# Folded positional weights, four heads' values in one group, and a rewritten order of work in the attention rounds

## The diff under test

In the setup, `dct` and `w_proj` are multiplied into one 40 x 192 matrix `wmel`, and `wq` and `w_pos` into columns appended to the split weights `wsp`. In a round, the mel logarithms go straight through `wmel`; the positional terms of four heads come from `hsp` and the folded columns in one group of five matmuls, twice a round; the values of four heads are computed at once; the row sums' inverses go through a transpose instead of a matmul with the identity; the copies of `vtmp` move from ScalarE to VectorE, and much of every engine's order in a round is new.

```diff
@@ setup, TensorE
-                ins = m(tps[:, p:p + 1], wpz[:, p].rearrange("d r i n -> d (r i n)"), vmu[:, p:p + 1], start=True, stop=True)
-            ins.then_inc(cq_mm, 1)
+                for k in range(2):
+                    for i in range(2):
+                        rows = slice(64 * i, 64 * i + 64)
+                        m(folded(i, k)[:, p], wqT[rows, p, k * 128:(k + 1) * 128], wpz[rows, p, 0, i], start=True, stop=True)
+            m(qps[1][0:MELS, 0:D], dct[:], wproj[:], start=True, stop=True)
...
@@ a round, TensorE
-                    if bq is not None and s - 1 in QK_SLOT:
...
-                        m(qps[use % 2][:, 0:FRAMES], wpz[:, p].rearrange("d r i n -> d (r i n)"), qu[:, p], start=True, stop=True).then_inc(q_mm, 1)
+                    if bq is not None and s in QW_SLOT:          # QW_SLOT = {1: 0, 5: 1}
+                        use = QW_USE[QW_SLOT[s]]
+                        q_freed(pe, bq, use)
+                        col = ALL_COLS + 128 * QW_SLOT[s]
+                        for k, (wk, xp, xk) in enumerate(PARTS):
+                            ins = m(qps[use % 2][:, 0:FRAMES], wsp[:, wk, col:col + 128], hsp[:, xp, xk], start=k == 0, stop=k == len(PARTS) - 1)
+                        ins.then_inc(q_mm, 1)
...
-                            m(tps[0:MFCC, 0:FRAMES], dct[:], logmel[:], start=True, stop=True).then_inc(t_mm, 1)
-                                ins = m(ps[:, t], mfcc[:, t * TP:(t + 1) * TP], wproj[:], start=True, stop=True)
+                            ins = m(ps[:, t], logmel[:, t * TP:(t + 1) * TP], wmel[:], start=True, stop=True)
...
-                            ins = m(tps[:, k * FRAMES + t * TP:k * FRAMES + (t + 1) * TP], each, ident[0:TP, 0:TP], start=True, stop=True)
+                            ins = nc.tensor.transpose(tps[:, k * FRAMES + t * TP:k * FRAMES + (t + 1) * TP], each, ident[0:TP, 0:TP])
...
-            def pair_values(b, p):
...
-                        for i in range(2):
-                            c = VC * ((h + i) % QUAD)
-                            ins = m(otps[c:c + VC, h // QUAD], vz[:, j, h + i], ptsb[:, i, j], start=j == 0, stop=j == NT - 1)
+            def quad_values(b, k):
+                if b is not None:
+                    pe.wait_ge(vz_in, 2 * b + 1 + k)
+                    if k == 0:
+                        wait(pe, ot_ev, b)
+                    pe.wait_ge(pt_ev, HEADS * b + QUAD * (k + 1))
+                    for j in range(NT):
+                        for i in range(QUAD):
+                            ins = m(otps[VC * i:VC * i + VC, k], vz[:, j, QUAD * k + i], ptsb[:, i, j], start=j == 0, stop=j == NT - 1)
...
@@ a round, VectorE: the positional terms, 8 instructions a round before and after
+                        for i in range(2):
+                            p = 2 * QW_SLOT[s] + i
+                            v.tensor_scalar(qw[halves[i], i], qps[use % 2][halves[i], 0:FRAMES], cq[halves[i], p:p + 1], None, ALU.add).then_inc(qw_hi, 1)
+                        for i in range(2):
+                            p = 2 * QW_SLOT[s] + i
+                            dve.wait_ge(qw_hi, done + i + 1)
+                            v.scalar_tensor_tensor(out=qw[halves[1 - i], i], in0=qps[use % 2][halves[i], 0:FRAMES], scalar=cq[halves[i], p:p + 1],
+                                                   in1=qw[halves[i], i].bitcast(F32), op0=ALU.add, op1=ALU.subtract).then_inc(q_ev[use % 2], 1)
```

More of the change, by code:

```diff
@@ L113, in tower @@
         mel = sb("mel", [2 * BINS, MELS])
-        dct = sb("dct", [MELS, MFCC])
-        wproj = sb("wproj", [MFCC + 1, D])
+        dct = sb("dct", [MFCC, MELS])
+        wproj = sb("wproj", [MFCC, D])
+        wmel = sb("wmel", [MELS + 1, D])
         wraw = sb("wraw", [128, 2, ALL_COLS])
-        wsp = sb("wsp", [128, 3, ALL_COLS], F32R)
+        wsp = sb("wsp", [128, 3, ALL_COLS + POS_COLS], F32R)
+        wqT = sb("wqT", [128, PAIRS, 256])
         wo = sb("wo", [128, NK, D])
@@ L203, in tower @@
         zero_st = sem("zero_st")
-        cq_mm = sem("cq_mm")
+        fold_mm = sem("fold_mm")
+        qw_hi = sem("qw_hi")
         ini = sem("ini")
@@ L272, in q_evacuated, with folded, pos_cols @@
             wait(eng, q_ev[use % 2], q_count(b, use))
+        def folded(i, k):
+            return (tps, cps)[i][:, k * 128:(k + 1) * 128].rearrange("q (p n) -> q p n", n=N_POS)
+        def pos_cols(rows, slot, i):
+            return wsp[rows, slot, ALL_COLS:ALL_COLS + POS_COLS].rearrange("q (p i n) -> q p i n", i=2, n=N_POS)[:, :, i]
         def rounds(eng, body):
@@ L414, in body @@
                         g.tensor_tensor(c_y[:], c_v[:], power[:, 0:NT], ALU.pow).then_inc(c_ch, 1)
+                    if bc is not None and s == 4:
+                        apart(pool, READY, (c_ch, C_CHAIN * bc + C_CHAIN))
                         g.tensor_tensor(xb[:], x1[:], hxl[:, :, 0:D], ALU.add).then_inc(c_xb, 1)
@@ L420, in body @@
                         g.tensor_copy(xs[:, :, D:256], xs[:, :, 128:D]).then_inc(x_dup, 1)
-                    if bq is not None and s == 5:
-                        vz_copy(bq, 0)
-                    if bd is not None and s == 6:
+                    if bd is not None and s == 4:
                         pool.wait_ge(d_ev, D_USES * bd + 3)
@@ L429, in body @@
                         g.tensor_tensor(t_y[:], t_v[:], power[:], ALU.pow).then_inc(t_ch, 1)
+                    if bq is not None and s == 5:
+                        vz_copy(bq, 0)
             rounds(pool, body)
@@ L453, in body @@
                         a.activation(kk[:, p], ps[:, 1], ACT.Copy).then_inc(q_ev[QK_USE[p] % 2], 1)
+                    if bc is not None and s == 1:
+                        act.wait_ge(inv_mm, bc + 1)
+                        wait(act, ot_ev, bc)
+                        a.activation(inv_b[:], tps[:, 0:NK * FRAMES].rearrange("p (k n) -> p k n", k=NK), ACT.Copy).then_inc(inv_ev, 1)
                     br, pair = biases(s, bq, bb_)
@@ L469, in body @@
                                          scale=-1.0, accum_out=rs[:, t, s:s + 1]).then_inc(p_exp, 1)
[L470 to L479, removed]
+                    if bt is not None and s == 1:
+                        act.wait_ge(t_mm, T_USES * bt + 1)
+                        a.activation(sq[:], tps[0:2 * BINS, 0:FRAMES], ACT.Square).then_inc(t_ev, 1)
+                    if bc is not None and s == 3:
                         b0 = C_CHAIN * bc
@@ L484, in body @@
                         a.activation(junk[:], x1[:, 1], ACT.Square, accum_out=ss[:, 1:2]).then_inc(c_ch, 1)
-                    if bd is not None and s == 1:
-                        act.wait_ge(d_mm, D_USES * bd + 2)
-                        a.activation(sige[:], cps[0:TP, 0:NT * EXPERTS].rearrange("p (t n) -> p t n", t=NT), ACT.Exp, scale=-1.0).then_inc(d_ev, 1)
+                    if bt is not None and s == 3:
+                        act.wait_ge(t_mm, T_USES * bt + 2)
+                        a.activation(logmel[0:MELS], tps[0:MELS, 0:FRAMES], ACT.Ln, bias=tiny[:, 0:1]).then_inc(t_ev, 1)
+                    if bt is not None and s == 4:
+                        act.wait_ge(t_mm, T_USES * bt + 3)
+                        wait(act, hx_st, 32 * bt)
+                        a.activation(hx[:, :, 0:D], bank2(tps, D, TP), ACT.Copy).then_inc(t_ev, 1)
                     if bc is not None and s == 4:
@@ L497, in body @@
                         a.activation(gT[:, 1], ps[:, 1], ACT.Gelu, bias=b1[:, 1:2]).then_inc(c_ev, 1)
[L498 to L504, removed]
-                        act.wait_ge(t_mm, T_USES * bt + 4)
[L506 to L520, removed]
+                        act.wait_ge(c_mm, C_USES * bc + 4)
+                        a.activation(gT[:, 2], tps[:, 0:FRAMES], ACT.Gelu, bias=b1[:, 2:3]).then_inc(c_ev, 1)
+                    if bt is not None and s == 7:
+                        act.wait_ge(t_mm, T_USES * bt + 4)
                         if bq is not None:
@@ L537, in _ @@
                 dve.wait_ge(w_hi, k + 1)
-                v.tensor_tensor(wsp[half, 1 + k], wraw[half, k], wsp[half, 2 * k].bitcast(F32), ALU.subtract).then_inc(ini, 1)
-            dve.wait_ge(cq_mm, 1)
-            v.tensor_copy(cq[:], tps[:, 0:PAIRS]).then_inc(ini, 1)
+                v.tensor_tensor(wsp[half, 1 + k, 0:ALL_COLS], wraw[half, k], wsp[half, 2 * k, 0:ALL_COLS].bitcast(F32), ALU.subtract).then_inc(ini, 1)
+            dve.wait_ge(fold_mm, 1)
+            v.tensor_copy(cq[:], qps[0][:, 0:PAIRS]).then_inc(ini, 1)
+            v.tensor_copy(wmel[0:MELS], qps[1][0:MELS, 0:D]).then_inc(ini, 1)
+            dve.wait_ge(w_hi, 6)
+            for k, half in ((0, slice(0, 128)), (1, slice(64, 128))):
+                for i in range(2):
+                    v.tensor_tensor(pos_cols(half, 1 + k, i), folded(i, k)[half], pos_cols(half, 2 * k, i).bitcast(F32), ALU.subtract).then_inc(ini, 1)
             def pt_copy(b, h):
@@ L546, in pt_copy @@
                     dve.wait_ge(pt_mm, n + 1)
```

(205 more changed lines are left out.)

126 lines of the change are left out of this document (39 added, 87 removed).

## What the kernel has to compute

```python
mfcc = jnp.einsum('bnm,km->bnk', log_energies, dct)          # 40 mel bands -> 13
out = mfcc @ w_proj + b_proj                                 # 13 -> 192
...
h1 = _rmsnorm(x, norm1_w)
q = (h1 @ wq).reshape(b, l, H, DK)                           # H = 8, DK = 64
k = (h1 @ wk).reshape(b, l, H, DK)
v = (h1 @ wv).reshape(b, l, H, DV)                           # DV = 24
qw = jnp.einsum('bihd,hdn->bihn', q, w_pos)                  # w_pos: 8 x 64 x 32
qr = jnp.einsum('bihn,ijn->bhij', qw, basis)
uk = jnp.einsum('hd,bjhd->bhj', u_param, k)[:, :, None, :]
vw = jnp.einsum('hd,hdn->hn', v_param, w_pos)
vr = jnp.einsum('hn,ijn->hij', vw, basis)[None]
bias = (qr + uk + vr) * scale
scores = jnp.einsum('bihd,bjhd->bhij', q, k) * scale + bias
attn = jax.nn.softmax(scores, axis=-1)
out = jnp.einsum('bhij,bjhd->bihd', attn, v)
out = out.reshape(b, l, H * DV) @ wo + bo
```

## Where the time went without the edit

| | us |
|---|---|
| median of 3 runs (2248.63 to 2255.05) | 2250.64 |
| profiled execution, its own time | 2256.45 |
| its span in the trace | 2254.7 |
| one round in the steady stretch (25 rounds in 200 to 1100 us) | 36.0 |
| busy over the span: TensorE / VectorE / ScalarE / GpSimd | 2069.0 / 1365.8 / 1103.7 / 704.0 |

### One profiled run, no edit

How to read it: one execution, slowest core, us unless ns; L and a number is a source line. 1 busy time by engine, 2 the same in 40 slices (tenths; PEclk the granted TensorE clock), 3 DMA queues, 4 the chain that set the end, 5 groups by cost and what they waited for, 6 DMA issues and landing times. The chain is left out here.

```text
span 2254.7 us, 46810 instructions
## 1 busy us (share of the span) xinstructions
PE 2069.0 (92%) x13522; PEld 1700.7 (75%) x13522; DVE 1365.8 (61%) x3632; ACT 1103.7 (49%) x2680; POOL 704.0 (31%) x587
## 2 busy tenths in 40 slices
PE   2999999999999999999996699989999999999997
PEld 1677777777777777777774577778888888888886
DVE  1577767677776767677673577744555554555531
ACT  2677777767777777777763222122222222222221
POOL 0122122121212212121221000236665566665563
PEclk9899999999999999999997899999999999999998
DMA  5555655555555655555561633325454444454442
GB/s 142 156 146 147 168 143 163 148 158 151 151 163 144 167 147 155 150 156 161 143 165 50 161 103 102 93 54 89 91 97 77 73 78 88 91 98 76 73 80 31
DMA packets 317544, 272.43 MB, mean 121 GB/s; under 512 B 80740, under 2 KB 304822, under 8 KB 317494
## 3 DMA queue, kind: packets, MB, share of 16 engines
q1 hardware_dynamic: 238374, 235.01, 39.0%
q0 software_dynamic: 70656, 30.65, 9.6%
q10 hardware_dynamic: 8464, 6.15, 0.9%
HBM read 150.73 MB, written 120.54 MB: 120 GB/s over the span
## 5 line engine op out<-in xcount | busy, mean ns | idle before, releaser
L1134 POOL DMA_INDIRECT out<-ff_y,ff_idxs x128 | 261.8, 2045 | 245.5 <-DVE ff_y L1417 187.9
L1194 ACT ACTIVATE ff_sg<-ffp_g 128x500 f32<-128x500 f32 x192 | 112.9, 588 | 400.3 <-PE ffp_g L1529 369.9
L1121 POOL DMA_INDIRECT ff_xg<-xs_d,ff_idxg x128 | 205.1, 1603 | 297.1 <-issue 283.6
L468 ACT ACTIVATE sb_prob<-sb_ssb,sb_mx 125x250 f32<-125x250 f32 x512 | 253.1, 501 | 58.6 <-DVE sb_mx L562 58.6
L1541 PE MATMUL ffp_d<-ff_wd,ff_wide 128*125 128x192 f32 x1536 | 261.2, 327 | 16.0 <-DVE ff_wide L1404 15.2
L1404 DVE TENSOR_TENSOR ff_wide<-ff_sg,ffp_u 128x500 f32<-128x500 f32 x192 | 129.4, 674 | 221.1 <-PE ffp_u L1529 219.5
L1541 PEld LDWEIGHTS ffp_d<-ff_wd,ff_wide 128*125 128x125 f32 x1536 | 247.8, 188 | 19.9 <-issue 18.2
L1529 PE MATMUL ffp_g<-ff_xsp,ff_wsp 128*128 128x500 f32 x960 | 251.8, 392 | 1.6 <-DVE ff_xsp L1276 1.6
L1529 PE MATMUL ffp_u<-ff_xsp,ff_wsp 128*128 128x500 f32 x960 | 249.6, 390 | 0.0
L548 DVE COPY sb_ptsb<-ps_ptps 125x500 f32<-125x500 f32 x256 | 172.9, 675 | 123.8 <-PE ps_ptps L716 120.6
L1529 PEld LDWEIGHTS ffp_g<-ff_xsp,ff_wsp 128*128 128x128 f32 x960 | 180.2, 189 | 39.3 <-issue 2.7
(11 more groups left out here) (181 smaller groups left out, 3664.4 us busy)
## 6 DMA issues: line engine op xcount, KB each, us to landing
bias_d<-sb_rsb SPq DMA_DIRECT2D x256, 219.6 KB
sb_bsk<-bias_d SPq DMA_DIRECT2D x256, 218.8 KB
hx_d<-sb_hx SPq DMA_DIRECT2D x32, 336.0 KB
sb_hxl<-hx_d SPq DMA_DIRECT2D x32, 336.0 KB
ff_wd<-WdT SPq DMA_DIRECT2D x16, 576.0 KB
xs_d<-sb_xs SPq DMA_DIRECT2D x32, 238.0 KB
bias_d<-sb_rsb SPq DMA_DIRECT2D x256, 25.5 KB
sb_bsk<-bias_d SPq DMA_DIRECT2D x256, 25.4 KB
```

The costliest lines, as they stand in the source:

```text
L468: a.activation(prob[:, s % 2, t], ssb[:, s % 2, t], ACT.Exp, bias=mx[:, s % 2, t:t + 1], scale=-1.0, accum_out=rs[:, t, s:s + 1]).then_inc ...
L1121: g.indirect_dma_start(xg[:, t], None, xs_d[:, :], bass.IndirectOffsetOnAxis(idxg[:, t:t + 1], 0), bounds_check=last).then_inc(gat, 16)
L1134: g.indirect_dma_start(out_d[:, :], bass.IndirectOffsetOnAxis(idxs[:, t:t + 1], 0), y[:, t], None, bounds_check=last, compute_op=ALU.add). ...
```

## A guess before measuring

TensorE was taken to bound the attention rounds, with the experts' half unchanged. Net 3.5 us less work over 32 rounds is 112 us, so 2251 - 112 is about 2139 us, range 2108 to 2175 us.

## Timing with the edit

Change in run time: +1.5%.

The changed kernel takes 2286.22 us (median of four runs, 2285.52 to 2287.66) against 2252.85 us for the kernel before in the same comparison: a ratio of 1.015 (95% interval 1.013 to 1.017). It is 33 us slower, where 2139 us was predicted. The profiled execution has a span of 2285.1 us.

A forecast was written before the change was run, and what follows sets the result against it.

The forecast's parts named there:

- TensorE limits the attention part, and what leaves its queue shortens the round nearly one for one: Attention rounds: TensorE busy 34.5 of 36.0 us, VectorE 25.8, ScalarE 26.7; work removed from TensorE shortens the round almost equally.
- The work removed is 3.5 us a round: TensorE, each attention round: positional, dct, inverse and value work goes, 1.3 us of reduced-precision matmuls comes; net 3.5 us less.
- The step on which most doubt lay: Attention values on TensorE: four heads cost about what two did, two groups of about 1.05 us replacing 3.9 us.
- The 4 us added for the setup: Setup before the rounds: folding the weights adds about 4 us.
- The waits stay as they are, 1.5 us a round: TensorE in attention rounds: 1.5 us of waits left unchanged, one cause removed but VectorE and ScalarE chains showing more.
- the 0.72 us for `qw`: TensorE's wait ahead of the second value projection for VectorE's qw, 0.72 us a round; the new order removes its cause.
- The clock stays full: TensorE in attention rounds: stated at full granted clock while busy 861 of 900 us; no clock loss included.
- The strongest way to the other side: Attention rounds: four heads' values gain nothing, TensorE waits another 2.2 us; round 36.4 us, time 2266 us; slower given 0.05.

## Review

### Why the prediction was wrong

The prediction said 2139 us, in four steps; the kernel took 2286 us, and the direction was wrong too.

*TensorE limits the attention part, and what leaves its queue shortens the round nearly one for one.* This held only under a condition. With two parts of the change, the values of four heads at once and the transposed inverses, put into the kernel before and its order kept, 2.1 us of TensorE's work went out of a round, and the time fell by only 0.4% (to 2246 us), since waits of 0.4 to 1.0 us for VectorE and ScalarE came in place of the work. An engine that is 96% busy can still have other engines' chains right behind it. In the changed kernel with one VectorE copy moved (the one named below), 3.8 us less work made the round 3.3 us shorter than before the change.

*The work removed is 3.5 us a round.* Nearly right. With that copy moved a round is 32.7 us, of which TensorE waits 1.9 us, so its work is 30.8 us, against 36.0 - 1.4 = 34.6 us before: 3.8 us less. The step on which most doubt lay, that four heads cost what two did, held: sixteen instructions for four heads on four groups of columns take 1.05 us, as eight for two heads did. The Trainium skill, "TensorEngine Tiling (Array Packing)", Performance Considerations, names fourfold column tiling for a left operand of 32 columns; the trace agrees at least for the step from two to four (8 instructions in 1.04 us, 16 in 1.05 us). The 4 us added for the setup had no row behind it: the first Gelu table load comes at 121.0 us after the change, at 122.8 us before.

*The waits stay as they are, 1.5 us a round.* This is the step that failed. They became 4.3 us. The new order on VectorE has the copy `xnT` behind four `qw` instructions that still had to wait for their matmuls, so it started 3.7 us after its input was ready, and TensorE's gate matmul stood 2.37 us for it in every round. The argument in the prediction was about one wait that goes away, the 0.72 us for `qw`, and that one did go; the new programs of VectorE and TensorE lay open in the diff, and following slot 1 through both could have shown a consumer whose producer stood behind something issued later.

*The clock stays full.* It was said of the kernel before and silently carried over. After the stand of 2.37 us the granted clock is 0.72 and 0.85 over the next 8 us, and 0.93 on average (1.00 before). With the stand filled by unused matmuls, and the copy arriving as late as before, the clock was 1.00 and the kernel took 2226 us instead of 2286: the lowered clock alone cost 60 us, 2.2 us in a steady round. TensorE's busy time gives 2.5 us for the same (33.2 us, the mean of a short and a long round, against 30.7 us with the copy moved). By the Trainium skill, "TensorE: Matmul & The Clock Gate", What's actually happening, the clock is set by how busy the engine has recently been; the trace and that run agree.

So the main cause of the slower kernel is one VectorE copy, `xnT`, in the wrong place: it made TensorE stand 2.37 us once a round, and the stand lowered TensorE's clock. With the copy moved ahead of `qw`, the rest of the change untouched, the kernel took 2147.7 us, 0.953 of the kernel before (0.9505 to 0.9551), and 138 us less than the changed kernel. That is within 9 us of the prediction, in part because 0.3 us more work removed than forecast and 0.4 us more waiting (1.9 us, not 1.5) nearly cancel. In a round, 37.5 us against 36.0: 3.8 us less work, 2.9 us more waiting and 2.2 us for the clock (sum 1.3 of the 1.5 us). The strongest way to the other side that the prediction named was half of it: it had 2.2 us of new waiting (2.9 us came), but with values that gain nothing, and no clock. (Its round of 36.4 us is 36.5 us by its own terms.)

### What to carry to other kernels

When the order of several engines' programs is rewritten, follow for each TensorE instruction where its producer stands in the other engine's program and what stands ahead of it there: an instruction whose input is early must not stand behind one whose input comes late. Then read the granted clock together with the waits; a stand that recurs can cost nearly as much again in the microseconds behind it (here 2.2 us beside 2.6 us), and putting unused work into the wait tells the two apart. Moving a consumer's producer forward helps only if its input is ready: with `xnT` copied first 138 us were gained; with the `h2sp` instructions, whose input came late, moved forward as well, 28 us of it were lost again.

### What the runs showed of the hardware

- A stand of 2.37 us once a round was enough to bring the clock to 1.2 GHz for part of the time behind it. With `xnT` copied first, stands of 1.1, 0.5 and 0.3 us were left, and the clock was 1.00 in the steady rounds. Short stands are not always harmless: with the four heads' values and the transposed inverses alone in the old order, where no wait was longer than 1.04 us, the granted clock was 0.95 in three of 24 steady rounds.
- The drop does not fall alike in all rounds of the changed kernel: with the same instructions they take 36.8 us at a mean clock of 0.95 and 38.3 us at 0.91, by turns. Why they alternate was not tried.
- Matmuls with 32 output columns on four groups of columns cost as much in sum as on two: 16 instructions in 1.05 us, 8 in 1.04 us, each 0.375 us long.
